# A recurrent recommender: the augmented state as a high and a low part in two of its three products, with a new instruction order in the steady step

## The edit

The augmented state gets a high part (`ah_hi`, ScalarE, after `r`) and a low part (`ah_lo`, VectorE, after `rhn`), and the reset and update products with it become three fp32r passes each, with split weights. The product with `rh` stays float32. Orders change: on PE `z` goes ahead of `nx`, `attention_2` ahead of the next step's input product for `r`, and the product with `rh` ahead of the next step's input product for `z`. On ACT the split of the next input goes to the head of the step. On DVE that split goes to the head as well, three attention operations ahead of `zn`, and the product of state and candidate (`hc`) right behind `h`.

```diff
--- before.py
+++ after.py
@@ -43,7 +43,7 @@
 
 (W_IR, W_IZ, W_IN, W_HR, W_HZ, W_HN, W_ARX, W_AUX, W_AHX, W_ARH, W_AUH, W_AHH,
  W_DU, W_DC, W_DH, WEIGHTS) = range(16)
-SPLIT = W_ARH
+SPLIT = W_AHH
 INPUT = W_IN + 1
 
 
@@ -122,6 +122,8 @@
         score_dram = nc.dram_tensor("score_dram", [G, B], fp32, kind="Internal").ap()
 
         ah = sb("ah", [P, 2, B])
+        ah_hi = sb("ah_hi", [P, B], fp32r)
+        ah_lo = sb("ah_lo", [P, B], fp32r)
         ar = sb("ar", [P, B])
         au = sb("au", [P, B])
         su = sb("su", [P, B])
@@ -182,6 +184,7 @@
         spread = [sem(f"spread{j}") for j in range(G)]
         ar_done, au_done, ah_done = map(sem, ("ar_done", "au_done", "ah_done"))
         ar_ready, au_ready, hhat_ready = map(sem, ("ar_ready", "au_ready", "hhat_ready"))
+        ah_hi_ready, ah_lo_ready = map(sem, ("ah_hi_ready", "ah_lo_ready"))
         rh_ready, su_ready, keep_ready, take_ready, ah_ready, constants_set, dnn_made = map(
             sem, ("rh_ready", "su_ready", "keep_ready", "take_ready", "ah_ready", "constants_set", "dnn_made"))
         dnn1_done, dnn2_done, dnn3_done, dnn_step, var_ready, std_ready, y_ready, stored = map(
@@ -371,16 +374,20 @@
                 if isinstance(i, int) and t == T:
                     act.wait_ge(fix_turned, 2)
                     nc.scalar.activation(user_t[:], ps_x[:], ACT.Copy).then_inc(fix_copied, 1)
+                if not opening(i, k) and exists(i, k + 1):
+                    split_x(i, k + 1)
                 if gru:
                     act.wait_ge(r_done, t + 1)
                     nc.scalar.activation(r[:], ps_r[:], ACT.Sigmoid, bias=bias_r[:]).then_inc(r_ready, 1)
+                    if exists(i, k - 1 - LAG):
+
+                        act.wait_ge(ah_ready, s)
+                        nc.scalar.activation(ah_hi[:], ah[:, (k - 1 - LAG) % 2, :], ACT.Copy).then_inc(ah_hi_ready, 1)
                 if opening(i, k) and k == G - 1:
                     act.wait_ge(fix_turned, 1)
                     nc.scalar.activation(cand_t[:], ps_att[:], ACT.Copy).then_inc(fix_copied, 1)
                 if scores_later(i, k):
                     make_score(group(i, k - 2))
-                if not opening(i, k) and exists(i, k + 1):
-                    split_x(i, k + 1)
                 if gru:
                     act.wait_ge(z_done, t + 1)
                     nc.scalar.activation(z[:], ps_z[:], ACT.Sigmoid, bias=bias_z[:]).then_inc(z_ready, 1)
@@ -466,6 +473,8 @@
                                         ALU.subtract).then_inc(w_ready, 1)
 
             nc.vector.memset(ah[:, 1, :], 0.0).then_inc(aug_zeroed, 1)
+            for state in (ah_hi, ah_lo):
+                nc.vector.memset(state[:].bitcast(fp32), 0.0).then_inc(aug_zeroed, 1)
 
             def split_x(i, k):
 
@@ -495,17 +504,21 @@
                 s = t - LAG
                 gru, aug = exists(i, k), exists(i, k - LAG)
                 slot = k % RING
+                if not opening(i, k) and exists(i, k + 1):
+                    split_x(i, k + 1)
                 if gru:
 
                     dve.wait_ge(nh_done, t + 1)
                     dve.wait_ge(r_ready, t + 1)
                     nc.vector.scalar_tensor_tensor(out=rhn[:], in0=ps_nh[:], scalar=col(HH_N), in1=r[:],
                                                    op0=ALU.add, op1=ALU.mult).then_inc(rhn_ready, 1)
+                    if exists(i, k - 1 - LAG):
+                        dve.wait_ge(ah_hi_ready, s)
+                        nc.vector.tensor_tensor(ah_lo[:], ah[:, (k - 1 - LAG) % 2, :], ah_hi[:].bitcast(fp32),
+                                                ALU.subtract).then_inc(ah_lo_ready, 1)
                     dve.wait_ge(nx_done, t + 1)
                     dve.wait_ge(rhn_ready, t + 1)
                     nc.vector.tensor_tensor(n_pre[:], ps_nx[:], rhn[:], ALU.add).then_inc(n_pre_ready, 1)
-                    if not opening(i, k) and exists(i, k + 1):
-                        split_x(i, k + 1)
                 if opening(i, k) and k == 0:
                     split_x(0, 1)
                 if gru:
@@ -515,9 +528,6 @@
                     if opening(i, k) and k == G - 1:
                         dve.wait_ge(fix_copied, 1)
                         product(i, 0)
-                    dve.wait_ge(n_ready, t + 1)
-                    nc.vector.scalar_tensor_tensor(out=zn[:], in0=z[:], scalar=1.0, in1=n[:],
-                                                   op0=ALU.subtract, op1=ALU.mult).then_inc(zn_ready, 1)
                 if ends_group(i, k - 1):
 
                     g = group(i, k - 1)
@@ -525,22 +535,29 @@
                     if isinstance(i, int) and g == 0:
                         dve.wait_ge(att_c_ready, 1)
                     nc.vector.tensor_tensor(att_v1[:], ps_att[:], att_c[:], ALU.add).then_inc(v1_ready, 1)
+                    dve.wait_ge(v1_ready, g + 1)
+                    nc.vector.tensor_scalar(att_n1[:], att_v1[:], 0.0, col(ATT_A1), ALU.min, ALU.mult).then_inc(n1_ready, 1)
+                    dve.wait_ge(n1_ready, g + 1)
+                    nc.vector.scalar_tensor_tensor(out=att_o1[:], in0=att_v1[:], scalar=0.0, in1=att_n1[:],
+                                                   op0=ALU.max, op1=ALU.add).then_inc(o1_ready, 1)
+                if gru:
+                    dve.wait_ge(n_ready, t + 1)
+                    nc.vector.scalar_tensor_tensor(out=zn[:], in0=z[:], scalar=1.0, in1=n[:],
+                                                   op0=ALU.subtract, op1=ALU.mult).then_inc(zn_ready, 1)
                 if aug:
                     old = ah[:, (k - LAG - 1) % 2, :]
                     for p, (cols, _, _) in enumerate(pieces(gru)):
                         dve.wait_ge(ar_ready, aug_count(s, p))
                         count(dve, ah_ready, aug_count(s - 1))
                         nc.vector.tensor_tensor(rh[:, cols], ar[:, cols], old[:, cols], ALU.mult).then_inc(rh_ready, 1)
-                if ends_group(i, k - 1):
-                    dve.wait_ge(v1_ready, g + 1)
-                    nc.vector.tensor_scalar(att_n1[:], att_v1[:], 0.0, col(ATT_A1), ALU.min, ALU.mult).then_inc(n1_ready, 1)
-                    dve.wait_ge(n1_ready, g + 1)
-                    nc.vector.scalar_tensor_tensor(out=att_o1[:], in0=att_v1[:], scalar=0.0, in1=att_n1[:],
-                                                   op0=ALU.max, op1=ALU.add).then_inc(o1_ready, 1)
                 if gru:
                     dve.wait_ge(zh_ready, t + 1)
                     dve.wait_ge(zn_ready, t + 1)
                     nc.vector.tensor_tensor(h[:, slot, :], zh[:], zn[:], ALU.subtract).then_inc(h_ready, 1)
+                if gru and not opening(i, k):
+                    if k % G == 0:
+                        dve.wait_ge(att1_done, group(i, k))
+                    product(i, k)
                 if opening(i, k) and k < LAG - 1:
                     split_x(i, k + 2)
                 if gru:
@@ -578,7 +595,7 @@
                         dve.wait_ge(keep_ready, aug_count(s, p))
                         dve.wait_ge(take_ready, aug_count(s, p))
                         nc.vector.tensor_tensor(new[:, cols], take[:, cols], keep[:, cols], ALU.subtract).then_inc(ah_ready, 1)
-                if gru and not (opening(i, k) and k < G - 1):
+                if opening(i, k) and k >= G - 1:
                     if k % G == 0:
                         dve.wait_ge(att1_done, group(i, k))
                     product(i, k)
@@ -656,7 +673,7 @@
             turn_x(0, 1)
             pe.wait_ge(att_w_ready, 1)
             pe.wait_ge(rest_w_loaded, 16)
-            pe.wait_ge(aug_zeroed, 1)
+            pe.wait_ge(aug_zeroed, 3)
 
             def attention_1(i, k):
 
@@ -713,7 +730,6 @@
                 s = t - LAG
                 hi, lo = h_hi[:, (k - 1) % RING, :], h_lo[:, (k - 1) % RING, :]
                 state_hi, state_lo = h_hi[:, (k - LAG) % RING, :], h_lo[:, (k - LAG) % RING, :]
-                old = ah[:, (k - LAG - 1) % 2, :]
 
                 pe.wait_ge(h_hi_ready, t)
                 mm(ps_r[:], w_hi[:, W_HR, :], hi, start=False, stop=False)
@@ -724,29 +740,32 @@
                 exact(ps_nh, W_HN, hi, lo, True, True).then_inc(nh_done, 1)
                 if scores_later(i, k):
                     attention_3(i, k - 2)
+                exact(ps_z, W_HZ, hi, lo, False, True).then_inc(z_done, 1)
                 input_gate(i, k, ps_nx, W_IN, n_pre_ready, True).then_inc(nx_done, 1)
-                exact(ps_z, W_HZ, hi, lo, False, True).then_inc(z_done, 1)
                 if ends_group(i, k - 1):
                     attention_1(i, k - 1)
 
                 count(pe, hhat_ready, s)
                 exact(ps_a, W_ARX, state_hi, state_lo, True, False)
-                count(pe, ah_ready, s)
-                mm(ps_a[:], w[:, W_ARH, :], old, start=False, stop=True).then_inc(ar_done, 1)
+                count(pe, ah_hi_ready, s)
+                mm(ps_a[:], w_hi[:, W_ARH, :], ah_hi[:], start=False, stop=False)
```

(13 more changed lines are left out.)

## The program it belongs to

```python
def gru_step(h, x):                       # h, x: [512, 128]
    i_r, i_z, i_n = split(x @ gru_W_ih.T + gru_b_ih)
    h_r, h_z, h_n = split(h @ gru_W_hh.T + gru_b_hh)
    r = sigmoid(i_r + h_r);  z = sigmoid(i_z + h_z)
    n = tanh(i_n + r * h_n)
    return (1 - z) * n + z * h            # hs: all 50 states

unit = concat([hs, cand, hs - cand, hs * cand])
att = sigmoid(prelu(prelu(unit @ W1 + b1) @ W2 + b2) @ W3 + b3)

def aug_step(h, x, s):                    # x one of hs, s its att
    r = sigmoid([x, h] @ aug_Wr + aug_br)
    u = s * sigmoid([x, h] @ aug_Wu + aug_bu)
    h_hat = tanh([r * h, x] @ aug_Wh + aug_bh)
    return (1 - u) * h + u * h_hat
```

## Baseline

| what | value |
|---|---|
| median of 3 runs | 580.32 us (578.48 to 580.44) |
| the profiled execution | 578.85 us, its span 577.0 us |
| busy, share of the span | PE 94%, DVE 81%, ACT 50%, POOL 41% |
| busy in the 84 us from 184 to 268 us | PE 83.25, DVE 71.77, ACT 45.43 us |
| TensorE's granted clock in that stretch | 1.00 of full |
| the chain that ended last, by engine | PE 79%, DVE 9%, POOL 5%, ACT 3%, issue 3% |

### One profiled run, no edit

The page is one execution under the profiler, slowest core; times in us unless marked ns, Lnnn a source line. Parts: engine busy times, 40 slices in busy tenths (PEclk is TensorE's granted clock), DMA queues, the critical chain, the costliest instruction groups (busy, mean ns, idle before and its releaser), DMA issues.

```text
span 577.0 us, 7053 instructions
## 1 busy us (share of the span) xinstructions
PE 541.7 (94%) x2185; PEld 348.8 (60%) x2185; DVE 468.4 (81%) x780; ACT 290.1 (50%) x456; POOL 237.2 (41%) x269
## 2 busy tenths in 40 slices
PE   3877999999999999999999999999999999998983
PEld 1543675665666765766756756756756657755670
DVE  5668888888898898888888888978888888886575
ACT  1443555555555555555555545555545555554450
POOL 6777554363453543543534535444444443000000
PEclk9999999999999999999999999999999999999995
DMA  5423401322332213222213214213104215002100
GB/s 113 53 52 46 114 24 30 95 30 31 86 32 56 62 32 84 33 30 91 32 23 93 34 20 98 30 18 101 27 20 104 25 23 101 1 1 73 39 2 0
DMA packets 15739, 28.26 MB, mean 49 GB/s; under 512 B 5302, under 2 KB 5687, under 8 KB 15724
## 3 DMA queue, kind: packets, MB, share of 16 engines
q0 software_dynamic: 6656, 13.64, 17.0%
q1 hardware_dynamic: 9068, 14.44, 8.0%
HBM read 27.96 MB, written 0.11 MB: 49 GB/s over the span
## 4 chain that ended last, share of the span: by engine, by line
PE 79%; DVE 9%; POOL 5%; ACT 3%; issue 3%; DMA 1%; DVEq 0%
PE ps_a L735 7%; PE ps_a L749 7%; PE ps_au L738 5%; PE ps_a L633 4%; POOL rows L304 4%; PE ps_z L633 4%; PE ps_a L635 4%; PE ps_a L634 4%; PE ps_z L634 4%; PE ps_z L635 4%; PE ps_x L624 3%; PE ps_att L676 2%; PE ps_att L680 2%; PE ps_r L719 2%; PE ps_att L669 2%
## 5 line engine op out<-in xcount | busy, mean ns | idle before, releaser
L304 POOL DMA_INDIRECT rows<-recent_emb,idx_now x200 | 216.3, 1082 | 62.4 <-issue 59.4
L336 POOL TENSOR_TENSOR pace<-identity 128x1 f32<-128x1 f32 x41 | 8.4, 206 | 177.8 <-DVE h L543 177.7
L549 DVE TENSOR_TENSOR h_lo<-h,h_hi 128x512 fp32r<-128x512 f32 x50 | 34.7, 693 | 36.3 <-ACT h_hi L404 36.3
L413 ACT ACTIVATE hhat<-ps_a,sm 128x512 f32<-128x512 f32 x45 | 31.0, 688 | 60.4 <-PE ps_a L749 60.4
L386 ACT ACTIVATE z<-ps_z,bias_z 128x512 f32<-128x512 f32 x50 | 34.4, 689 | 44.5 <-PE ps_z L635 41.3
L400 ACT ACTIVATE au<-ps_au,sm 128x512 f32<-128x512 f32 x50 | 34.5, 690 | 36.3 <-PE ps_au L738 36.3
L533 DVE TENSOR_TENSOR rh<-ar,ah 128x512 f32<-128x512 f32 (+1 forms) x55 | 35.2, 640 | 19.3 <-ACT ar L397 19.2
L397 ACT ACTIVATE ar<-ps_a,sm 128x512 f32<-128x512 f32 (+1 forms) x50 | 32.9, 659 | 35.1 <-PE ps_a L735 22.9
L735 PE MATMUL ps_a<-ah,w 128*128 128x512 f32 x90 | 46.0, 592 | 0.0
L738 PE MATMUL ps_au<-ah,w 128*128 128x512 f32 x90 | 46.0, 592 | 0.0
L749 PE MATMUL ps_a<-rh,w 128*128 128x512 f32 x90 | 45.9, 592 | 0.0
(11 more groups left out here) (173 smaller groups left out, 1295.9 us busy)
## 6 DMA issues: line engine op xcount, KB each, us to landing
score_all<-score_dram SPq DMA_DIRECT2D x50, 256.0 KB, 3.8
rows<-recent_emb,idx_now POOLq DMA_INDIRECT x200, 3.5
w<-weights SPq DMA_DIRECT2D x2, 384.0 KB, 3.7
score_dram<-score SPq DMA_DIRECT2D x13, 8.0 KB
w<-weights SPq DMA_DIRECT2D x1, 192.0 KB, 2.6
idx_raw<-recent_idx SPq DMA_DIRECT2D x1, 100.0 KB, 2.0
w<-att_w SPq DMA_DIRECT2D x1, 64.0 KB, 3.7
w_diag<-att_w SPq DMA_DIRECT2D x4, 4.0 KB, 2.8
```

The source lines that it names most:

```text
L304: nc.gpsimd.indirect_dma_start(rows[:, k % RING, c, :], None, recent_emb, bass.IndirectOffsetOnAxis(ap=idx_now[:, (k // AHEAD) % 2, k % AH ...
L549: nc.vector.tensor_tensor(h_lo[:, slot, :], h[:, slot, :], h_hi[:, slot, :].bitcast(fp32), ALU.subtract).then_inc(h_lo_ready, 1)
```

## Forecast, written ahead of the run

Steady steps were taken as bound by TensorE, VectorE close behind and taking over in plain steps. Attention steps give 8 to 10 us, shorter products 2 to 4, together about 12: 568 us, range 556 to 582.

## Measured

Run time went down by 3.9%.

| | time, us | ratio to before, 95% interval |
|---|---|---|
| before | 580.38 (578.48 to 580.54, 4 runs) | |
| after | 557.45 (556.97 to 557.85, 4 runs) | 0.9606 [0.9586, 0.9626] |

What follows compares the result with a forecast made beforehand.

Steps and rivals of the forecast that it cites:

- the 12 that were added up: Whole kernel: 8 to 10 us from the attention steps plus 2 to 4 us of TensorE's 15 us, about 12 us.
- the size on TensorE: Two products in 45 steady steps: three passes take 0.69 instead of 0.86 us, 0.17 us each, 15 us in all.
- the size of VectorE's plain step: VectorE, step without attention: ah_lo adds 0.6 us, hc in the hole gives about 0.6 back; 9.3 to 9.5 us.
- what followed from it: Plain steps: VectorE takes over as the limit, so only 2 to 4 us of TensorE's 15 us count.
- the attention steps: Earlier VectorE operations remove most of TensorE's 10.5 us of waits for att_o, and TensorE catches up: 8 to 10 us.
- the place of hc: VectorE's plain steps: hc moves into the 0.77 us hole behind h and gives about 0.6 us back per step.
- The rival: Longer VectorE list delays rh, h, h_hi: 0.3 us per step, 13 us, 588 us; slower by over 0.5% 0.14.

## Afterwards

### Why the prediction was right in direction and too small

**Main cause.** The kernel went from 580.4 to 557.4 us because two products in each steady step hold TensorE for 0.69 instead of 0.86 us, because VectorE, which must make one more operand for that, got the room for it in the same change, and because the new order took away TensorE's waits for the attention. With the three-pass products alone the kernel took 581.3 us, so they bring nothing by themselves; with the new order alone it took 570.1 us, under half of the gain. The decisive move is that of hc, the product of state and candidate, into the 0.77 us in which VectorE waited for ScalarE's high part of h: with the three-pass products and that one move the kernel took 564.5 us, and with everything but that move 586.0 us.

The time measured lies inside the range of 556 to 582 us, but 1.5 us from its fast end, and the gain of 22.9 us is nearly twice the 12 that were added up: the range held by its width, not by its sum.

**Right: the size on TensorE.** The prediction took 0.17 us per product, 15 us in 90 products. In the trace after, three passes take 0.69 us; a group of four steps, with eight such products, fell from 41.21 us with the new order alone to 39.98 with TensorE as the limit, 0.15 us per product. With the order already new, the shorter products brought 12.6 us (570.05 to 557.45); with VectorE's subtraction for the low part left out as well, they brought 14.3 (555.74). The Trainium skill, FP8 and Floating Point Precision, section TensorE Precision Notes, says that true FP32 is four passes through the array. The trace roughly agrees, with 0.86 us for one float32 product against 0.23 us for one fp32r pass, a factor of 3.7.

**Right: the size of VectorE's plain step.** A step without attention was put at 9.3 to 9.5 us, since hc would go into the hole and ah_lo would cover the wait of n_pre; it measured 9.33.

**Wrong: what followed from it.** The prediction went on that VectorE therefore takes over as the limit in the plain steps, and counted only 2 to 4 of the 15 us. This is the term that was mis-sized: it measured 12.6 us. The engines don't have to keep step in every step, only over a group of four. After the change TensorE's plain steps are 8.98 to 9.17 us and VectorE's 9.33, so VectorE falls behind: rhn started 2.04 us after TensorE's first pass in the step at 297.65 us, and 2.38, 2.73 and 2.90 us in the next three. In the attention step TensorE has the longer list (13.0 us from 284.65 to 297.65, VectorE 12.1 to 12.2 from rhn to rhn), and VectorE makes the lag good. The group is 39.98 us where VectorE has one subtraction less and 40.1 where TensorE has one pass less in each step: the two engines are within 0.2 us of each other, and neither relief alone gave more than 1.7 us.

The sums to compare were those of a whole group. There VectorE had more room than the one hole of a plain step: before, it was busy for 35.8 of 41.90 us (by its share of the stretch from 184 to 268 us, 71.77 of 84), and of the idle 6.1 us it waited 5.14 for ScalarE, 3.16 of them for h_hi and the rest in the attention step and the step behind it. After, it is busy for 38.1 of 40.15 us (79.80 of 84), and waits 1.06 us for ScalarE, never for h_hi. Four more subtractions thus fitted into a shorter group.

**Slightly too large: the attention steps.** The prediction gave them 8 to 10 us, from 10.5 us of waits of TensorE's weight loads for att_o. The wait did go. With the order alone TensorE's attention step fell from 13.98 to 13.33 us, 7.2 us over the eleven of the steady steps. Neither total of the view of waits before gives this: the weight loads' row has 10.5 us, the matmuls' own row of the same wait 4.9. The starts of the matmuls do (timeline of PE, before): 0.77 us lie between these two, where a pass takes 0.23, and another 0.1 us is lost right behind.

```profile
302.41 0.40 PE L635 MATMUL ps_r<-x_lo,w_hi 128*128 128x512 f32 x1
303.18 1.13 PE L676 MATMUL ps_att<-att_o,w_diag 128*128 128x512 f32 x2 [0.37 <-DVE att_o L538]
```

**Missed.** Between the last two attention groups 2.8 us were gained, most of it 2.12 us in which TensorE had waited for the last hc. The prediction weighed the place of hc only in the plain steps.

**The rival.** The prediction's way to a slower kernel was that the longer VectorE list, with zn behind three attention operations, would delay rh, h and h_hi by 0.3 us per step, to 588 us. (Its own sum, 580 and 13, makes 593.) The change shows no such delay. Without the move of hc the kernel did take 586.0 us, near that number, but in another way: VectorE's plain step grew by 0.63 us to 9.93, with TensorE waiting 0.69 us for ah_lo, while VectorE's attention step, where zn stands behind the attention operations, got shorter, 12.7 to 12.8 us from rhn to rhn against 13.24. So a longer list in the plain steps does cost that much; the change paid for it with the move of hc.

**Open.** Which of the other moved operations (attention operations, the split of the next input, the places of z and of the product with rh) brings the last 7.0 us was not separated; the traces show only that they come from TensorE's wait for att_o in the attention step. The move of hc alone, with the float32 products kept, was not run. In a group before TensorE waited for VectorE only at att_o, so what it should bring by the trace is the 2 to 3 us at the last attention group, an estimate. And VectorE's group of 40.1 us is not its work alone: it holds 1.06 us of waits for ScalarE, and no run took those away.

### What to carry to other kernels

Where two engines run in-order lists over a period of several unequal steps, add up each engine's list over the whole period before naming the limit: one that is slower in three steps can make it good in the fourth. Where a change shortens one engine's list by loading another, look for waits on the one that is loaded: here an operation whose inputs were ready, moved into such a wait, made the room. Judge such a pair of edits together: here the shorter products alone measured as nothing (581.3 us), and the whole change without the one move as a loss (586.0 us).

### What the runs showed of the hardware

In the trace after, VectorE's operations overlap where they are independent: with a duration of 0.68 to 0.69 us, ah_lo to n_pre and n_pre to zh started 0.60 us apart, while hc started 0.72 us after the h that it reads, and ah 0.79 us after take. So the order of a list costs VectorE time even without any other engine: in these pairs dependent neighbours cost 0.1 to 0.2 us more than independent ones. The Trainium skill, VectorE: DVE Perf Modes, section The DRAIN you can't avoid, says that a semaphore between chained copies costs nothing extra, and that an operation that is not held starts earlier. The starts 0.60 us apart agree with the second; no run here has the same operations with and without a semaphore, so the first is not tested.
